# Four heads in one query or key tile of the local layers, rotary halves in two column blocks, regrouped by DMA

## The chip, the cores and the metric

The kernel runs on the 8 cores of one Trainium2 chip. Every core runs the same program on its own 256 tokens and the tokens ahead of them that they need; nothing is exchanged. The time is the device time of the slowest core in microseconds (us).

## The reference

Two blocks on a sequence of 2048 tokens of width 128: causal attention with 16 heads of 64, and then six local layers, which take a little more than half of the time. One local layer, for 16 heads:

```python
def attn_layer(x, Wqkv, qs, ksc, Wo):
    q, k, v = jnp.split(x @ Wqkv, 3, -1)          # per head: 64 columns
    q = l2norm(q) * qs
    k = l2norm(k) * ksc
    q = q * cos * scale + rotate_half(q) * sin * scale
    k = k * cos * inv + rotate_half(k) * sin * inv
    return local_attention(q, k, v) @ Wo          # windows of 32 keys back
for i in range(6):
    x = attn_layer(shift_tokens(x), Wqkv[i], ...) + x
    x = ffn_layer(shift_tokens(x), ln_g[i], ...) + x
```

`rotate_half` exchanges the two halves (32 values each) of a head and turns one sign. `l2norm` divides by the root of the sum of the 64 squares of a head.

## The kernel before

Activations are kept transposed: 128 features on the partitions, tokens on the columns. The local layers are `windowed_layers`. The tokens of a core are cut in two stretches `s` (early and late), and the heads in two groups `g` of eight, which gives 24 phases `(l, s, g)`, numbered p = 0 to 23. Each phase has one to three blocks of 66 to 96 queries, 50 blocks in all (`ITEMS2`, number j).

**Tiles.** Before a phase's scores its queries and keys are made in eight tiles (`TILES`), each of two heads and one role (query, i even, or key, i odd), 66 to 272 columns wide. For one tile:

- TensorE, `project` (L1199): two matmuls, with the weights (`shared_b`) and with the same weights with the halves of each head exchanged (`shared_a`, "turned", laid out on the host), to `left` and `right` in PSUM.
- ScalarE (L1114) squares `left`; TensorE, `squares` (L1206), sums them over each head with the matrix `pairones`; ScalarE takes logarithm and exponential (L1122, L1127), which gives one over the norm, `rnorm`.
- VectorE (L1347): two products `parts` of `left` and `right` with the rotary tables (`shared_c`) and a column of q or k scales. GpSimd (L1090) adds them to `rot`. VectorE, `rescale` (L1356), multiplies with `rnorm` and writes `qk`, where a head's 64 features stand on 64 partitions in a row.

`tile_stream` gives the order: `squares` two tiles behind `project`, `rescale` three behind. There are three buffers of each kind and two pairs of PSUM banks.

**Blocks.** A block does `scores` (mask matmuls L1230, then L1235 on `qk`), the row maximum and subtraction on VectorE (L1364, L1368), `exp` on ScalarE (L1134), the row sum on VectorE (L1374), the division on GpSimd (L1098), transposes (`turn`, L1244) and `weigh` (L1257). After a phase comes `output` (L1269), and after the second group of a stretch the feed-forward part, `mean` to `down` (L1279 to L1304), whose last step L1434 writes `xa`, the input of the next layer for this stretch.

**Order.** `layers_steps` writes one list of steps, and every engine walks it in this order and waits on semaphores. Each block has five slots; `fill` puts tile steps of the next phases into them, up to two phases ahead, but not before the `down` of the layer ahead for the same stretch (`may_stream`). So from layer 1 on eight tiles of a phase and some of the next come in one block right behind `down`. The first scores of a phase (k = 0) wait for `rescaled` of its last tile.

**Queues.** All DMAs go out on SP. `load_first` loads tables and the first layer's weights near the end of the causal part; `load(l)` loads a layer's weights (9 DMAs, 3.7 MB; `load(0)` and `load(1)` at the start, the others when the `down` of the late stretch two layers ahead has written `xa`). Nothing else uses SP in these layers. At the start GpSimd clears four buffers (L1073) and then signals `cleared`, for which VectorE waits ahead of its first step.

## Time and profile before

| | us |
|---|---|
| median of 3 runs | 1221.29 (1218.31 to 1298.82) |
| the profiled execution | 1218.8 |
| its span, slowest core (6) | 1217.0 |
| spans of the 8 cores | 1208.6 to 1217.0 |
| busy, whole span: TensorE, VectorE, ScalarE, GpSimd | 994.6, 814.4, 595.1, 460.6 |
| causal part | up to about 550 |
| local layers | about 550 to 1213 |

The longest of the three runs fell into a state in which one die's clock is lower; the rest is read from the other runs. A row of the timeline gives start, length, engine, line, operation, what is written and read, partitions x columns and, in brackets, how long the engine had been idle and who ended it. PE is TensorE, DVE VectorE, ACT ScalarE, POOL GpSimd, SPq the DMA issues of SP. The granted clock of TensorE is a share of 2.4 GHz.

### The profile page before, as it was taken

The numbers are of one execution on the slowest core, as the hardware profiler recorded it, in microseconds if no ns is written. First come the engines' busy times: TensorE is split into PE (matmuls) and PEld (weight loads), VectorE is DVE, ScalarE is ACT, GpSimd is POOL, SyncE is SP. The second block draws the span as 40 slices with busy tenths as digits, with TensorE's granted clock in tenths as the row PEclk, the third lists the DMA queues.
The fourth block names the chain that finished last, engine by engine and source line by source line (L and its number), as shares of the span: only waits on it lengthen the run. The fifth ranks groups of instructions, "written<-read, shape, count | busy, mean of one in ns | idle before, by whom it ended". The sixth has DMA issues, their size and how long they took to land. (4 is left out here: it accounts for less than half of the span.)

```text
span 1217.0 us, 17630 instructions; the slowest of 8 cores (1208.6 to 1217.0 us)
## 1 busy us (share of the span) xinstructions
PE 994.6 (82%) x5604; PEld 669.1 (55%) x5604; DVE 814.4 (67%) x1418; ACT 595.1 (49%) x1256; POOL 460.6 (38%) x466
## 2 busy tenths in 40 slices
PE   5659878988898789986798888888888888886875
PEld 2335436443554355534475766666676676674753
DVE  2856765677557745645677788788877767864572
ACT  3413323433343333434564767557676576564552
POOL 1214663367345725543342334233232332321230
PEclk9959889988998989997998999999999899877895
DMA  7173125312531252306000012004003002100000
GB/s 192 34 166 69 27 71 107 66 26 63 106 65 27 54 115 62 111 1 182 1 1 1 1 46 78 1 2 122 1 2 121 2 1 73 50 1 1 1 2 5
DMA packets 31579, 62.53 MB, mean 51 GB/s; under 512 B 7584, under 2 KB 17022, under 8 KB 27518
## 3 DMA queue, kind: packets, MB, share of 16 engines
q1 hardware_dynamic: 31488, 61.40, 20.3%
q8 instruction: 47, 0.77, 0.3%
q14 instruction: 44, 0.36, 0.1%
HBM read 29.79 MB, written 0.13 MB: 25 GB/s over the span
## 5 line engine op out<-in xcount | busy, mean ns | idle before, releaser
L421 ACT ACTIVATE pt<-ps 128x460 f32<-128x460 f32 (+3 forms) x256 | 128.6, 520 | 278.2 <-PE ps L545 230.4
L347 POOL TENSOR_TENSOR keysum<-pt,keysum 128x460 f32<-128x460 f32 (+3 forms) x160 | 181.8, 1136 | 115.7 <-ACT pt L421 103.0
L659 DVE TENSOR_REDUCE mpart<-ps 128x1 f32<-128x1024 f32 (+3 forms) x128 | 140.8, 1118 | 111.3 <-PE ps L519 88.9
L1090 POOL TENSOR_TENSOR rot<-parts 128x192 f32<-128x192 f32 (+6 forms) x192 | 113.4, 594 | 248.1 <-DVE qk L1356 125.9
L1347 DVE SCALAR_TENSOR_TENSOR parts<-ps,qkcols,shared_c 128x224 f32<-128x224 f32 (+12 forms) x384 | 140.4, 411 | 93.9 <-ACT square L1114 80.5
L1098 POOL TENSOR_TENSOR probs<-probs,rden_l 96x1024 f32<-96x1024 f32 (+4 forms) x50 | 86.7, 1735 | 180.4 <-DVE rden_l L1378 180.4
L544 PE MATMUL ps<-qx,kx 128*128 128x460 f32 (+3 forms) x256 | 118.1, 461 | 31.8 <-DVE qm L670 29.9
L1199 PE MATMUL ps<-xa,shared_b 128*128 128x224 f32 (+12 forms) x384 | 109.8, 371 | 37.9 <-DVE parts L1347 18.8
L563 PE MATMUL ps<-pt,vv 128*64 128x460 f32 (+3 forms) x512 | 117.4, 570 | 0.0
L1206 PE MATMUL ps<-square,pairones 128*128 128x224 f32 (+12 forms) x384 | 103.4, 354 | 2.6 <-DVEq L1390 1.3
L519 PE MATMUL ps<-kx,qx 128*128 128x512 f32 (+3 forms) x256 | 85.4, 420 | 23.1 <-DMA km<-shared_a 9.8
L1199 PE MATMUL ps<-xa,shared_a 128*128 128x224 f32 (+12 forms) x384 | 102.8, 352 | 0.0
L544 PEld LDWEIGHTS ps<-qx,kx 128*128 128x128 f32 x256 | 53.1, 208 | 90.3 <-issue 74.5
L1199 PEld LDWEIGHTS ps<-xa,shared_b 128*128 128x128 f32 x384 | 69.8, 208 | 56.5 <-DVE parts L1347 31.0
L545 PE MATMUL ps<-qm,km 66*128 66x460 f32 (+3 forms) x256 | 97.7, 382 | 0.0
L1127 ACT ACTIVATE rnorm<-logs,lncols 128x192 f32<-128x192 f32 (+6 forms) x192 | 87.2, 454 | 8.9 <-DVE qk L1356 2.9
L1114 ACT ACTIVATE square<-ps 128x192 f32<-128x192 f32 (+6 forms) x192 | 61.3, 319 | 50.1 <-PE ps L1199 48.3
L1356 DVE SCALAR_TENSOR_TENSOR qk<-rnorm,rot 128x192 f32<-128x192 f32 (+6 forms) x192 | 82.4, 450 | 4.5 <-ACT rnorm L1127 3.1
L1122 ACT ACTIVATE logs<-ps,lncols 128x192 f32<-128x192 f32 (+6 forms) x192 | 80.0, 417 | 6.6 <-PE ps L1206 3.7
L1206 PEld LDWEIGHTS ps<-square,pairones 128*128 128x128 f32 x384 | 69.7, 203 | 21.0 <-issue 12.7
L1199 PEld LDWEIGHTS ps<-xa,shared_a 128*128 128x128 f32 x384 | 74.8, 210 | 1.5
L1140 ACT ACTIVATE vb<-ps 128x512 f32<-128x512 f32 (+4 forms) x50 | 29.8, 597 | 83.4 <-PE ps L1214 83.3
(148 smaller groups left out, 1781.3 us busy)
## 6 DMA issues: line engine op xcount, KB each, us to landing
kx<-shared_a SPq DMA_DIRECT2D x24, 256.0 KB, 3.1
kx<-shared_b SPq DMA_DIRECT2D x24, 256.0 KB, 3.4
km<-shared_a SPq DMA_DIRECT2D x24, 256.0 KB, 4.0
shared_b<-in_Wqkv SPq DMA_DIRECT2D x6, 1024.0 KB, 6.7
shared_a<-in_turned SPq DMA_DIRECT2D x6, 1024.0 KB, 10.0
qx<-shared_c SPq DMA_DIRECT2D x64, 64.0 KB, 2.9
wv_l<-in_Wqkv SPq DMA_DIRECT2D x6, 512.0 KB, 11.3
wo_l<-in_Wo SPq DMA_DIRECT2D x6, 512.0 KB, 12.5
```

The source lines that it names most:

```text
L347: nc.gpsimd.tensor_tensor(out, new, old, ALU.mult if first else ALU.add).then_inc(summed[False], 1)
L421: nc.scalar.activation(pt[:, (KB * n + kb) % PT_BUFFERS, q], score_bank(x)[:, q], ACT.Exp, scale=DH ** -0.5).then_inc(pt_ready, 1)
L544: nc.tensor.matmul(bank[:, q0:CH], kx[u][:, keys], qx[u][:, q0:CH], start=True, stop=False)
L545: mm = nc.tensor.matmul(bank[:, q0:CH], km[u][:, keys], qm[u][:, q0:CH], start=False, stop=not own)
L563: nc.tensor.matmul(out_bank(h)[DH * half:DH * half + DH, q], vv[:, b, h % GROUP, :], pt[:, (KB * h + b) % PT_BUFFERS, q], start=b < 2, sto ...
L659: nc.vector.tensor_reduce(mpart[:, h % 2, i, k:k + 1], slot(n)[:, 0:k1 - k0], AX.X, ALU.max)\
L1090: nc.gpsimd.tensor_tensor(rot[:, tile_no(p, i) % TILE_BUFFERS, 0:cols], parts[:, t % TILE_BUFFERS, 0, 0:cols], parts[:, t % TILE_BUFFERS, ...
L1098: nc.gpsimd.tensor_tensor(buf, buf, rden[0:queries, j % 2, :].unsqueeze(2) .to_broadcast([queries, HEADS_AT_ONCE, keys]), ALU.mult).then_i ...
L1127: nc.scalar.activation(rnorm[:, tile_no(p, i) % TILE_BUFFERS, 0:cols], logs[:, 0:cols], ACT.Exp, scale=-0.5, bias=lncols[:, 2:3])\
L1199: mm = nc.tensor.matmul(out(use), w[:, l % 2, f:f + P], xa[l % 2][:, c0:c0 + cols], start=True, stop=True)
L1206: nc.tensor.matmul(side(n["side"])[:, 0:cols], pairones[:], square[:, tile_no(p, i) % TILE_BUFFERS, 0:cols], start=True, stop=True).then_i ...
L1347: ins = nc.vector.scalar_tensor_tensor(out=parts[:, t % TILE_BUFFERS, r, 0:cols], in0=src(use), scalar=qkcols[:, l % 2, k:k + 1], in1=tabl ...
```

## The change

A tile now has four heads of one role, so a phase has four tiles (i even query, i odd key; `QUADS` is two per phase), 96 in all. Its 128 partitions are the 32 first-half features of four heads in one column block and the 32 second-half features in another. The two projection matmuls of a tile give the two blocks; there are no turned weights any more, as the turned half is the other column block (`::-1` in the add).

- The weights of a layer come as 4 DMAs that gather pieces of 32 values (128 x 16 pieces each) into `shared_a`. `load(l)` has 10 DMAs.
- Rotary tables with the scale columns multiplied in are made on GpSimd (`make_tables`), eight of 511 columns for each layer: those of layer 0 at the start, ahead of the memsets, the others two at a time at the start of a phase. `shared_b` and a new tensor hold them for alternate layers. One more buffer, `halfrows` (2176 columns), is cleared at the start, and `load_first` has 15 DMAs of tables.
- ScalarE squares both blocks in one instruction, GpSimd adds the two squares to `norm2`, and TensorE makes one sum of squares per tile from it with `headones`.
- VectorE multiplies both blocks with a table in one instruction, GpSimd adds both blocks in one, and `rescale` writes both blocks to `halfrows`, with `rnorm` used twice.
- `tile_stream` has `squares` one tile behind `project` and `rescale` two behind, and `project` stands ahead of `squares`.
- SP moves each finished pair of query and key tiles with 8 DMAs (`move`), 32 partitions each, from `halfrows` to the rows of `qk` where the scores read a head's 64 features. The first scores of a phase wait for these DMAs (`moved`), and a `rescale` waits until the buffer it writes, two quads back, has been moved. SP now follows the list of steps: a later layer's `load` stands in it behind `down`, ahead of the moves of the phases that follow.

```diff
--- before.py
+++ after.py
...
+    for role in range(2):
+        for f in range(2):
+            split = io["Wqkv2"][l, :, role * INNER:(role + 1) * INNER].rearrange("d (h f e) -> d h f e", h=HEADS, f=2)
+            sp.dma_start(wqk[:, l % 2, 2 * role + f].rearrange("p (h e) -> p h e", h=HEADS), split[:, :, f, :]).then_inc(arrived, 16)
 def load_first(sp, io, keep):
...
-TILES = HEADS_AT_ONCE
+QUADS = HEADS_AT_ONCE // GROUP
+TILES = 2 * QUADS
...
-    for i in range(TILES + 3):
-        yield ([("squares", p, i - 2)] if 2 <= i < TILES + 2 else []) + ([("project", p, i)] if i < TILES else []) \
-            + ([("rescale", p, i - 3)] if i >= 3 else [])
+    for i in range(TILES + 2):
+        yield ([("project", p, i)] if i < TILES else []) + ([("squares", p, i - 1)] if 1 <= i < TILES + 1 else []) \
+            + ([("rescale", p, i - 2)] if i >= 2 else [])
...
+        l, s, g = PHASES[p]
+        if k == 0 and l + 1 < DEPTH:
+            steps += [("tables", l + 1, 2 * (2 * s + g) + f) for f in range(2)]
...
+        tables = [keep["shared_b"][:].rearrange("p (k f c) -> p k f c", k=4, f=2), sb("tables1", [P, 4, 2, CH])]
...
+        qk = sb("qk", [P, PHASE_BUFFERS, PAIRS // 2, 2, SPAN_MAX + WIN])
+        halfrows = sb("halfrows", [P, 2, 2, 2, SPAN_MAX + WIN])
+        square = sb("square", [P, 2, 2, SPAN_MAX + WIN])
+        norm2 = sb("norm2", [P, TILE_BUFFERS, SPAN_MAX + WIN])
...
+        parts = sb("parts", [P, TILE_BUFFERS, 2, 2, SPAN_MAX + WIN])
+        rot = sb("rot", [P, TILE_BUFFERS, 2, SPAN_MAX + WIN])
...
+        def halves(use):
+            w = PAIR_WIDTHS[use]
+            if use < TILES:
+                return ps[:, 4 * (use % 2):4 * (use % 2) + 2, 0:w]
+            return ps[:, 0:2, 0:w] if w > HALF_BANK else ps[:, use % 2, :].rearrange("p (f c) -> p f c", f=2)[:, :, 0:w]
...
-            for l in range(DEPTH):
-                if l >= 2:
-                    sp.wait_ge(xa_ready, 1 + 2 * (l - 1))
-                load(l)
+            def move(p, d):
+                quad, w = QUADS * p + d, tile_cols(p, 1)[1]
+                sp.wait_ge(rescaled, tile_no(p, 2 * d + 2))
+                if p >= PHASE_BUFFERS:
+                    sp.wait_ge(scores_full, sum(q <= p - PHASE_BUFFERS for q, _ in ITEMS2))
+                for r in range(GROUP):
+                    for f in range(2):
+                        row = DH * (r % 2) + HALF * f
+                        sp.dma_start(qk[row:row + HALF, p % PHASE_BUFFERS, 2 * d + r // 2, :, 0:w],
+                                     halfrows[HALF * r:HALF * r + HALF, quad % 2, :, f, 0:w]).then_inc(moved[quad % 2], 16)
+            load(0)
+            load(1)
+            for n, (kind, *args) in STEPS2:
+                if kind == "rescale" and args[1] % 2:
+                    move(args[0], args[1] // 2)
+                elif kind == "down" and args[1] == 1 and args[0] + 2 < DEPTH:
+                    sp.wait_ge(xa_ready, 1 + 2 * (args[0] + 1))
+                    load(args[0] + 2)
...
+            def make_tables(l, m):
+                role, turned_part = m // 4, m // 2 % 2
+                f = m % 2
+                if m == 0:
+                    if l == 0:
+                        gp.wait_ge(tables_in, 16 * TABLE_DMAS)
+                    if l >= 2:
+                        gp.wait_ge(rescaled, TILES * 4 * (l - 1))
+                nc.gpsimd.tensor_scalar(tables[l % 2][:, 2 * role + turned_part, f, 0:XCOLS - 1], raw_tables[:, 2 * role + turned_part, 0:XCOLS - 1],
+                                        qkcols[:, l, 2 * role + f:2 * role + f + 1], -1.0 if turned_part and f else 1.0, ALU.mult, ALU.mult)\
+                    .then_inc(tables_ready, 1)
+            for m in range(8):
+                make_tables(0, m)
+            for x in (xa[1], xb, gelu, hidden, halfrows):
...
-                    gp.wait_ge(pair_free[n["pair"] % 2], n["pair"] // 2 + 1)
                     t = tile_no(p, i)
+                    u = t % TILE_BUFFERS
+                    gp.wait_ge(squared, t + 1)
                     if t >= TILE_BUFFERS:
                         gp.wait_ge(rescaled, t - TILE_BUFFERS + 1)
-                    nc.gpsimd.tensor_tensor(rot[:, tile_no(p, i) % TILE_BUFFERS, 0:cols], parts[:, t % TILE_BUFFERS, 0, 0:cols], parts[:, t % TILE_BUFFERS, 1, 0:cols], ALU.add)\
-                        .then_inc(added, 1)
+                    nc.gpsimd.tensor_tensor(norm2[:, u, 0:cols], square[:, t % 2, 0, 0:cols], square[:, t % 2, 1, 0:cols], ALU.add).then_inc(norm2_ready, 1)
+                    gp.wait_ge(pair_free[n["pair"] % 2], n["pair"] // 2 + 1)
+                    nc.gpsimd.tensor_tensor(rot[:, u, :, 0:cols], parts[:, u, 0, :, 0:cols], parts[:, u, 1, ::-1, 0:cols], ALU.add).then_inc(added, 1)
+                elif kind == "tables":
+                    make_tables(*args)
...
+                    if t >= 2:
+                        act.wait_ge(norm2_ready, t - 2 + 1)
+                    nc.scalar.activation(square[:, t % 2, :, 0:cols], halves(n["pair"]), ACT.Square).then_inc(squared, 1)
...
-                    f = (i % 2) * INNER + (4 * g + i // 2) * P
+                    quad = (QUADS * g + i // 2) * P
                     wait_pair_free(pe, use)
-                    for out, w in ((left, wqk), (right, wturn)):
-                        mm = nc.tensor.matmul(out(use), w[:, l % 2, f:f + P], xa[l % 2][:, c0:c0 + cols], start=True, stop=True)
+                    for f in range(2):
+                        mm = nc.tensor.matmul(halves(use)[:, f, :], wqk[:, l % 2, i % 2 * 2 + f, quad:quad + P], xa[l % 2][:, c0:c0 + cols], start=True, stop=True)
...
-                    pe.wait_ge(squared, tile_no(p, i) + 1)
+                    pe.wait_ge(norm2_ready, tile_no(p, i) + 1)
...
-                        pe.wait_ge(rescaled, tile_no(p, TILES))
+                        for arrived in moved:
+                            pe.wait_ge(arrived, 16 * MOVE_DMAS * (p + 1))
...
-                    if i == 0:
-                        wait_weights(v, qk_in, QK_DMAS, l)
+                    v.wait_ge(tables_ready, 8 * l + 4 * (i % 2) + 4)
                     if t >= TILE_BUFFERS:
                         v.wait_ge(added, t - TILE_BUFFERS + 1)
                     v.wait_ge(squared, t + 1)
                     v.wait_ge(pair_full, use + 1)
-                    for r, src in ((0, left), (1, right)):
-                        k = 2 * (i % 2) + r
-                        ins = nc.vector.scalar_tensor_tensor(
-                            out=parts[:, t % TILE_BUFFERS, r, 0:cols], in0=src(use), scalar=qkcols[:, l % 2, k:k + 1],
-                            in1=tables[:, k, c0:c0 + cols], op0=ALU.mult, op1=ALU.mult)
+                    for r in range(2):
+                        ins = nc.vector.tensor_tensor(parts[:, t % TILE_BUFFERS, r, :, 0:cols], halves(use),
+                                                      tables[l % 2][:, 2 * (i % 2) + r, :, c0:c0 + cols], ALU.mult)
                     ins.then_inc(pair_free[use % 2], 1)
                 elif kind == "rescale":
                     p, i = args
                     cols = tile_cols(p, i)[1]
                     v.wait_ge(rnorm_ready, tile_no(p, i) + 1 + 1)
                     v.wait_ge(added, tile_no(p, i) + 1)
-                    nc.vector.scalar_tensor_tensor(out=qk[:, p % PHASE_BUFFERS, i, 0:cols], in0=rnorm[:, tile_no(p, i) % TILE_BUFFERS, 0:cols], scalar=1.0 / NORM_FLOOR,
-                                                   in1=rot[:, tile_no(p, i) % TILE_BUFFERS, 0:cols], op0=ALU.min, op1=ALU.mult).then_inc(rescaled, 1)
+                    quad = QUADS * p + i // 2
+                    if quad >= 2:
+                        v.wait_ge(moved[quad % 2], 16 * MOVE_DMAS * (quad // 2))
+                    nc.vector.scalar_tensor_tensor(out=halfrows[:, quad % 2, i % 2, :, 0:cols],
+                                                   in0=rnorm[:, tile_no(p, i) % TILE_BUFFERS, 0:cols].unsqueeze(1).to_broadcast([P, 2, cols]), scalar=1.0 / NORM_FLOOR,
+                                                   in1=rot[:, tile_no(p, i) % TILE_BUFFERS, :, 0:cols], op0=ALU.min, op1=ALU.mult).then_inc(rescaled, 1)
...
```

The order on SP, for the stretch from the loads of layer 3 to those of layer 4. Before (the weights of a layer, then the next layer's):

```order
L154 DMA qkcols<-in_qkcols 128x4
L155 DMA shared_b<-in_Wqkv 128x2048
L156 DMA shared_a<-in_turned 128x2048
L1055 DMA wv_l<-in_Wqkv 128x1024
L1056 DMA wo_l<-in_Wo 128x8x128
L1057 DMA w<-in_W 128x682
L1058 DMA w<-in_W 128x2x128
L1059 DMA w<-in_W 85x128
L1060 DMA ffcols<-in_ffcols 128x9
L154 DMA qkcols<-in_qkcols 128x4
L155 DMA shared_b<-in_Wqkv 128x2048
```

After. The rows `qk<-halfrows` are the moves (partitions x query and key x columns), the row `128x16x32` the query and key weights:

```order
L156 DMA shared_a<-in_Wqkv 128x16x32 x4
L1074 DMA wv_l<-in_Wqkv 128x1024
L1075 DMA wo_l<-in_Wo 128x8x128
L1076 DMA w<-in_W 128x682
L1077 DMA w<-in_W 128x2x128
L1078 DMA w<-in_W 85x128
L1079 DMA ffcols<-in_ffcols 128x9
L1090 DMA qk<-halfrows 32x2x224 x32
L1090 DMA qk<-halfrows 32x2x168 x32
L156 DMA shared_a<-in_Wqkv 128x16x32 x4
```

Between two layers' weights SP had nothing, and now has 64 DMAs, 16 for each of four phases; the rows of the scale columns, of `in_Wqkv` for `shared_b` and of `in_turned` are one row of four DMAs now.

The order on TensorE from the `down` of layer 1's late stretch (L1304, after it L1362) to the first scores of phase 10 (mask matmuls L1230, after it L1288). Before, the last twelve rows of the stretch:

```order
L1244 MATMUL ps<-ident,probs 116x84 x4
L1199 MATMUL ps<-xa,shared_b 128x192
L1199 MATMUL ps<-xa,shared_a 128x192
L1199 MATMUL ps<-xa,shared_b 128x224
L1199 MATMUL ps<-xa,shared_a 128x224
L1206 MATMUL ps<-square,pairones 128x192
L1199 MATMUL ps<-xa,shared_b 128x192
L1199 MATMUL ps<-xa,shared_a 128x192
L1206 MATMUL ps<-square,pairones 128x224
L1199 MATMUL ps<-xa,shared_b 128x224
L1199 MATMUL ps<-xa,shared_a 128x224
L1230 MATMUL ps<-maskqb,identb 96x512 x2
```

After, its last twelve rows, which reach back to the second tile of the burst:

```order
L1263 MATMUL ps<-norm,headones 128x192
L1256 MATMUL ps<-xa,shared_a 128x192 x2
L1263 MATMUL ps<-norm,headones 128x224
L1256 MATMUL ps<-xa,shared_a 128x224 x2
L1263 MATMUL ps<-norm,headones 128x192
L1263 MATMUL ps<-norm,headones 128x224
L1327 MATMUL ps<-aoT_l,wo_l 128x168 x4
L1302 MATMUL ps<-ident,probs 116x84 x4
L1256 MATMUL ps<-xa,shared_a 128x192 x2
L1256 MATMUL ps<-xa,shared_a 128x224 x2
L1263 MATMUL ps<-norm,headones 128x192
L1288 MATMUL ps<-maskqb,identb 96x512 x2
```

Ahead of the mask matmuls stand now two tiles and one sum of squares of phase 11, where four tiles of two heads and two sums stood; and the burst of phase 10 has four tiles instead of eight.

The order on GpSimd at the start of the local layers, before:

```order
L1068 UNCONDITIONAL_BRANCH
L1073 MEMSET xa 128x513
L1073 MEMSET xb 128x513
L1073 MEMSET gelu 128x720
L1073 MEMSET hidden 128x720
L1075 CAST identb<-ident 128x128
L1077 CAST maskqb<-maskq 96x2560
```

and after, where the row `ISA` loads code for the new kind of instruction:

```order
L1102 UNCONDITIONAL_BRANCH
L1116 ISA
L1116 TENSOR_SCALAR shared_b<-shared_c,qkcols 128x512 x8
L1123 MEMSET xa 128x513
L1123 MEMSET xb 128x513
L1123 MEMSET gelu 128x720
L1123 MEMSET hidden 128x720
L1123 MEMSET halfrows 128x2176
L1125 CAST identb<-ident 128x128
L1127 CAST maskqb<-maskq 96x2560
```

The eight table products and the memset of `halfrows` stand ahead of what the other engines wait for.

## Rows read from the trace of the kernel before

**Rows 1.** The head of the page of the kernel before

```profile
span 1217.0 us, 17630 instructions; the slowest of 8 cores (1208.6 to 1217.0 us)
```

**Rows 2.** Windows: length, busy (count) PE PEld DVE ACT POOL, clock, DMA share, GB/s

```profile
555.00:1213.00 658.00, 540.03 (x3810) 419.37 (x3808) 472.83 (x992) 394.50 (x900) 201.99 (x243) 0.90 0.10 31
```

**Rows 3.** Timeline of VectorE, four starts of the row maximum, layers 1 and 2

```profile
827.84 1.11 DVE L1364 TENSOR_REDUCE negmax<-ps 84x8 f32<-84x928 f32 x1
...
849.76 1.21 DVE L1364 TENSOR_REDUCE negmax<-ps 96x8 f32<-96x1024 f32 x1
...
861.22 1.21 DVE L1364 TENSOR_REDUCE negmax<-ps 96x8 f32<-96x1024 f32 x1
...
870.13 1.22 DVE L1364 TENSOR_REDUCE negmax<-ps 96x8 f32<-96x1024 f32 x1
```

**Rows 4.** Timeline of TensorE and VectorE in the burst of phase 10

```profile
830.91 0.59 PE L1199 MATMUL ps<-xa,shared_b 128*128 128x192 f32 x2 [1.41 <-DVE xa L1434]
...
848.03 0.60 PE L1230 MATMUL ps<-maskqb,identb 96*96 96x512 bf16 x2
...
836.55 0.35 DVE L1356 SCALAR_TENSOR_TENSOR qk<-rnorm,rot 128x192 f32<-128x192 f32 x1
...
841.29 1.69 DVE L1356 SCALAR_TENSOR_TENSOR qk<-rnorm,rot 128x192 f32<-128x192 f32 x4
```

**Rows 5.** Group of instructions, the page: busy us, mean ns, idle before

```profile
L1199 PE MATMUL ps<-xa,shared_b 128*128 128x224 f32 (+12 forms) x384 | 109.8, 371 | 37.9 <-DVE parts L1347 18.8
```

**Rows 6.** Groups of instructions by form, from 555 us on

```profile
L1347 DVE SCALAR_TENSOR_TENSOR parts<-ps,qkcols,shared_c 128x192 f32<-128x192 f32 x96 | 35.6, 412 | 25.2 <-ACT square L1114 22.1 <-POOL rot L1090 1.7 <-issue 1.2
...
L1090 POOL TENSOR_TENSOR rot<-parts 128x192 f32<-128x192 f32 x48 | 28.8, 599 | 91.5 <-DVE parts L1347 64.2 <-DVE qk L1356 27.2
...
L1347 DVE SCALAR_TENSOR_TENSOR parts<-ps,qkcols,shared_c 128x272 f32<-128x272 f32 x16 | 7.3, 497 | 6.1 <-ACT square L1114 6.1
...
L1090 POOL TENSOR_TENSOR rot<-parts 128x272 f32<-128x272 f32 x8 | 6.1, 768 | 11.3 <-DVE qk L1356 8.2 <-DVE parts L1347 3.1
```

**Rows 7.** Timeline of SP; landing of L307; L163 with ns min/median/max

```profile
130.35 0.59 SPq L307 DMA_DIRECT2D kx<-shared_b  x1
130.99 0.59 SPq L307 DMA_DIRECT2D km<-shared_a  x1
...
DMA to landing us min/median/max: 1.9/2.0/2.8
...
L163 SPq DMA_DIRECT2D shared_c<-in_rope x4: 432/432/438, 489.6 to 491.0; - x4
```

**Rows 8.** Timeline of SP, first and last weight load of layer 3

```profile
830.89 0.33 SPq L154 DMA_DIRECT2D qkcols<-in_qkcols  x1
...
840.88 0.69 SPq L1060 DMA_DIRECT2D ffcols<-in_ffcols  x1
```

**Rows 9.** Timeline of TensorE, burst start and first scores of phase 22

```profile
1128.75 1.01 PE L1199 MATMUL ps<-xa,shared_b 128*128 128x192 f32 x2 [0.94 <-DVE xa L1434]
...
1142.63 0.63 PE L1230 MATMUL ps<-maskqb,identb 96*96 96x512 bf16 x2 [1.86 <-DVE qk L1356]
```

**Rows 10.** Timeline, start of the local layers; group of the cast L1077

```profile
552.02 0.70 POOL L1073 MEMSET hidden<- 128x720 f32 x1
...
552.93 0.66 DVE L1395 TENSOR_TENSOR center<-x1T,ps 128x480 f32<-128x480 f32 x1 [1.64 <-POOL hidden L1073]
...
559.78 1.14 PE L1199 MATMUL ps<-xa,shared_b 128*128 128x240 f32 x2 [3.48 <-issue]
...
574.99 0.54 PE L1230 MATMUL ps<-maskqb,identb 80*80 80x448 bf16 x2 [2.27 <-DVE qk L1356]
...
L1077 POOL CAST maskqb<-maskq 96x2560 bf16<-96x2560 f32 x1 | 2.3, 2317 | 2.5 <-DMA maskq<-in_windows 2.5
```

**Rows 11.** Timeline of VectorE and GpSimd around 868 us

```profile
868.00 1.81 DVE L1403 TENSOR_TENSOR center<-center,rstd_l 128x168 f32<-128x168 f32 x1 [0.35 <-ACT rstd_l L1172]
...
867.73 1.89 POOL L1098 TENSOR_TENSOR probs<-probs,rden_l 96x1024 f32<-96x1024 f32 x1 [5.92 <-DVE rden_l L1378]
```

46 lines of the change are left out of this document (23 added, 23 removed).

## The prediction

> **What bounds the kernel now.** I read the page's head first: the slowest core spans 1217.0 us [rows 1]. The table of windows then splits it: the local layers run from about 555 to 1213 us and keep TensorE busy for 540 of 658 us, VectorE 473, ScalarE 395, GpSimd 202 [rows 2]. No engine is full. So I went on to the timeline of each engine over one stretch of 50 us that repeats for every half layer from layer 1 on. The starts of the row maximum L1364 (one a block) show it: 827.84, 849.76, 861.22, 870.13 [rows 3], steps of 21.9, 11.5 and 8.9 us; the fourth, from 870.13 to the next block, is about as long as the third. The long step is the one in which the last half layer's `down` arrives and the schedule puts all eight tiles of the next phase and four of the one after into one block. I call the eight the burst. The gains of the change lie there, so I ask what stands on its path.
>
> In the burst TensorE starts the first projection at 830.91 and reaches the scores of the new phase (mask matmul L1230) at 848.03, 17.1 us later [rows 4]. The first rescale lands at 836.55, 5.6 us after the start, the last four start at 841.29 and end at 842.98, 12.1 us after it [rows 4]. TensorE has about 5 us of other work (output, transposes, four tiles of the next phase; the change leaves two of twice the heads) between the last rescale and the scores, which today hides nothing, as `qk` is written in place.
>
> **The change, part by part.** *Removed.* 192 tiles become 96, each with the same two projection matmuls and one sum of squares: half of the 768 rows of L1199 at 0.37 us each [rows 5], and half of the sums L1206. On VectorE the product pass costs 412 ns at 192 columns and 497 at 272, so 1.06 ns a column over 209 ns fixed [rows 6]. Two blocks in one pass are 616 ns at 384 columns instead of two passes of 412. The rescale goes from two of 0.35 us [rows 4] to one of about 0.55. ScalarE halves its logarithms and exponentials and is not the bound.
>
> *Added on GpSimd.* The add `rot` is 599 ns at 192 columns and 768 at 272, 2.1 ns a column [rows 6]: 1.0 us at 384. Each tile has a new add `norm2` of 0.6 us, and the sum of squares on TensorE now waits for it, with one tile of lead instead of two. I walk a burst of four new tiles from these: projections 0.8 us each, square 0.5, `norm2` 0.6, matmul 0.5, logarithm and exponential 0.9, product 1.1, `rot` 1.0, rescale 0.55, GpSimd alternating `norm2` and `rot`. It puts the second rescale (the first group of four heads complete) at 9.2 us after the start and the fourth at 11. Eight old tiles took 12.1. So the burst itself gains only 1 us: it turns from a TensorE chain into a GpSimd and VectorE chain.
>
> *Added on SP: the moves.* Each group of four heads needs 8 DMAs of 32 partitions, 16 a phase, 384 in all, on one queue. The nearest row is L307 of the causal part, also 32 partitions from SBUF to SBUF: 130.35 to 130.99 is 0.64 us from one to the next, and landing takes 2.0 us [rows 7]. From below, DMAs over 128 partitions are 0.43 us each [rows 7]. I take 0.63, as shape and queue agree. The first group is ready at 9.2, its moves leave from 9.4 on, and the sixteenth, the last of the second group, at 9.4 + 15 x 0.63 = 18.85, and it lands at 20.85. The scores started at 17.1, so they start 3.7 us later. The work that hid the last rescale no longer covers the queue. At 0.43 us the end is at 9.4 + 15 x 0.43 + 2.0 = 17.85, only 0.75 late. Behind the scores on TensorE stand the value projection and every later matmul; VectorE's next step is their maximum.
>
> Where it strikes, phase by phase:
> - Phases 4, 8, 12, 16 (a burst, no weight load ahead): 4 x 3.7 = 15 us.
> - Phases 10, 14, 18: SP first issues the weights of a later layer, today from 830.89 until 840.88 + 0.69 [rows 8], 10.7 us after the burst starts, so the first move leaves at 11 to 12 instead of 9.4: 3 x 5.7 = 17 us.
> - Last layer: phase 22 has nothing between burst and scores, 1128.75 to 1142.63 = 13.9 us [rows 9] against 20.8: 6.9. Phases 21 and 23 are prepared within the block ahead (8.9 us, [rows 3]): their last rescale comes some 5.5 us into it, and 7 x 0.63 + 2.0 = 6.4 more make 11.9, about 3 late each. Together 13 us.
> - Entry. VectorE waits for `cleared`, now behind eight table products and the memset of `halfrows`. No GpSimd tensor_scalar stands in the trace. A cast is 0.9 ns a column (2317 ns for 2560, [rows 10]), so 0.5 us for 511 columns from below; the two-input add at 2.1 ns a column gives 1.3 from above. I take 0.8, as it has one wide input: 6.4 us for eight. The memset is 0.70 us for 720 columns [rows 10], about 1.9 for 2176. GpSimd also loads code once there, which the order shows as a row of its own and the trace does not price; I add 2 us (0 to 6). Today VectorE's first step starts at 552.93, right behind the memset at 552.02 [rows 10]. So all moves back by 10 us. The first burst, 559.78 to 574.99 = 15.2 us [rows 10], becomes 23 (wider tiles: second rescale at 11, 16 moves, landing): 8 more. Together 18 us.
>
> *Gains that stay.* In layer 0's first phases tiles are spread over the blocks and the moves have blocks to hide in: 12 new tiles, 0.65 us less VectorE time each by rows 4 and 6 (1.14 + 0.55 against 2 x 0.81 + 2 x 0.35): 8 us. The second phase of each of nine pairs loses its tail of small rescales and some TensorE time: 1.5 us each, 13 us. Phases 6 and 7, also spread: 3 us. The moves of these second phases have 9 to 20 us and are hidden; if they weren't, each would cost up to 7 us.
>
> Sum: 15 + 17 + 13 + 18 - 8 - 13 - 3 = +39 us. The profiled execution took 1218.8 us, its span 1217.0 plus 1.8, and lies 2.5 us under the median of 1221.3. 1218.8 + 39 = 1258 us.
>
> **The rivals.** *Moves issue faster.* DMAs of this shape may go out at 0.43 us [rows 7]. Nine exposures of 16 moves (phases 0, 4, 8, 10, 12, 14, 16, 18, 22) give back 15 x 0.2 = 3.0 us each, two of 8 half of it: 30 us, 1228 us. For it: nothing in those rows says what sets 0.59 against 0.43. Against: every 32-partition row of L307 has 0.59.
>
> *Faster than before, by hidden moves.* If the moves leave early enough that scores(p) never waits, the terms of 15, 17, 13 and 8 of the entry go: 1205. It also needs new tiles at 2.0 us apiece rather than 2.3 (GpSimd not on the path), 96 x 0.3 = 29 less: 1176. It decides when issue falls under (17.1 - 9.4 - 2.0)/15 = 0.38 us, below any row of SP's SBUF moves.
>
> *The weight load is the stall.* Query and key weights now arrive as 4 DMAs of 128 x 16 pieces of 128 bytes, 8192 pieces a layer, where rows of 8 KB came before. Bytes fall by 1 MB, so from below the load is shorter than today. From above, if pieces cost what a load's time per piece is now, SP's queue is held well past 10.7 us. With 10 us more in front of phases 10, 14 and 18 it is 1288. The Trainium skill, page "DMA: Bandwidth & Descriptors", section Specifications, asks for 512 bytes or more in a transfer for line rate; no row here is for 128 bytes.
>
> *GpSimd becomes the bound.* At 868.00 VectorE's product of two SBUF tensors takes 1.81 us and ends at 869.81, just after the GpSimd operation of 867.73 to 869.62 [rows 11]; by the rate of [rows 6] the same step would be near 0.4. So a VectorE step with two SBUF inputs waits while GpSimd works. The rescale is such a step. GpSimd now works 1.6 us of every tile instead of 2 x 0.6 = 1.2, plus two table products a phase. If some 40 of the 96 rescales on a path each wait out one add of 1.0 us beyond what I walked, the sum is 35 higher: 1293. The Trainium skill, page "SBUF — State Buffer", section Who interferes with whom, states the same: the pair of ports is locked for a whole instruction, and the later comer waits. The trace agrees: 1.81 us.
>
> **How the numbers follow.** Forecast 0.56 (its own range 1242 to 1276), faster issue 0.17, hidden moves 0.07, weight load 0.12, GpSimd 0.08. The time is that of the first. The range leaves out the hidden moves and half of the two dear cases' ends: 1222 to 1295. Two per cent of 1221.3 is 24.4 us, about what this measurement tells from no change: slower starts at 1245.7. Slower: nearly all of the forecast, the two dear rivals and a little of faster issue, 0.74. Same: the rest of faster issue, edges of the forecast, 0.20. Faster: 0.06.
>
> **What would show it.** SP's timeline: issue distance of the `qk<-halfrows` rows (0.63). Waits: L1288 (masks) waiting for the DMA of `halfrows`, 10 times and more, 3 to 8 us each. Starts of the row maximum (today's L1364): the long step stays at 22 to 28 us instead of falling. VectorE's first step of the layers at about 563. It would be wrong if the moves go out at under 0.5 us, if the tiles' walk in the burst is off by 2 us (9 x 2 = 18), or if the second phases of each pair also gain more than 1.5 us.

## The result and the profile after

The changed kernel took 1352.46 us in the median of four runs (1326.83 to 1378.27), the kernel before 1219.8 us in the median of its four beside it. In two of the four the cores of one die ran at a visibly lower clock; the undisturbed two are at 1327, and they are what is compared. Their ratio to before is 1.089, 95% interval 1.084 to 1.093: **slower by 9%**, some 108 us. The forecast was 1258 us, +39, with a range to 1295. In what follows each kernel's time is its ratio times 1219 us, the undisturbed time of before, so that kernels of different chips can be set side by side.

The head of the page of the changed kernel (span; busy time, share and instructions of each engine):

```profile
span 1325.0 us, 15983 instructions; the slowest of 8 cores (1312.6 to 1325.0 us)
...
PE 952.5 (72%) x5028; PEld 601.4 (45%) x5028; DVE 781.7 (59%) x1135; ACT 512.8 (39%) x968; POOL 546.0 (41%) x515
```

The span is 1325.0 us where it was 1217.0 [rows 1]. Windows of the local layers (length, busy time and count of PE, PEld, DVE, ACT, POOL, granted clock, DMA share, GB/s):

```profile
544.00:1325.00 781.00, 506.75 (x3238) 357.47 (x3238) 441.62 (x716) 314.31 (x614) 289.53 (x297) 0.77 0.21 46
```

The layers begin at 544.45 in this trace, at 550.4 in that of before, so 780.6 us to the end of the span stand against 666.6; the window of [rows 2] is the inner 658 of these. Over the whole 666.6 us TensorE was busy for 542 us and now is for 507, VectorE 475 and 442, ScalarE 396 and 314: the work that the change wanted to remove is gone. GpSimd has 290 instead of 205. The granted clock of TensorE, a mean over its two levels of 2.4 and 1.2 GHz, is 0.77 where it was 0.90.

The burst of phase 10 once more, timeline of VectorE, TensorE and SyncE's queue (start, length, engine, line, operation, count, idle time before it and what ended it; the first row of SPq is the query and key weights of a later layer, the second the end of that layer's load):

```profile
868.13 1.11 DVE L1427 TENSOR_REDUCE negmax<-ps 84x8 f32<-84x928 f32 x1
...
871.21 2.36 PE L1256 MATMUL ps<-xa,shared_a 128*128 128x192 f32 x6 [1.41 <-DVE xa L1497]
...
880.02 2.57 DVE L1418 SCALAR_TENSOR_TENSOR halfrows<-rnorm,rot 128x448 f32<-128x448 f32 x3
...
871.18 5.59 SPq L156 DMA_DIRECT2D shared_a<-in_Wqkv  x4
...
883.11 0.47 SPq L1079 DMA_DIRECT2D ffcols<-in_ffcols  x1
...
883.69 10.23 SPq L1090 DMA_DIRECT2D qk<-halfrows  x16
...
895.39 1.06 PE L1288 MATMUL ps<-maskqb,identb 96*96 96x512 bf16 x2 [7.46 <-issue]
...
898.45 1.22 DVE L1427 TENSOR_REDUCE negmax<-ps 96x8 f32<-96x1024 f32 x1 [11.41 <-PE ps L1293]
```

The projection of the burst starts at 871.21, the scores' mask at 895.39, 24.2 us later, where it was 17.1 [rows 4]; the last rescale is done at 882.59. SyncE is held by that layer's weights from 871.18 until 883.11 + 0.47 = 883.58, although the second rescale, for which the first move waits, was done at about 880.6; only then come 16 moves of 10.23 us in all. TensorE is idle for 7.46 us ahead of the mask. The step from one row maximum to the next is 30.3 us where it was 21.9 [rows 3]. These 16 moves, each 597 ns long, start 0.64 us apart:

```profile
L1090 SPq DMA_DIRECT2D qk<-halfrows x16: 586/597/605, 883.7 to 893.3; - x16
...
DMA to landing us min/median/max: 1.9/2.1/4.4
```

The second phase of a pair, which has its tiles prepared within the block ahead of it, waits as well. Phase 9, same columns:

```profile
841.85 1.81 DVE L1418 SCALAR_TENSOR_TENSOR halfrows<-rnorm,rot 128x400 f32<-128x400 f32 x2
...
842.44 11.33 SPq L1090 DMA_DIRECT2D qk<-halfrows  x16
...
844.85 0.56 DVE L1418 SCALAR_TENSOR_TENSOR halfrows<-rnorm,rot 128x400 f32<-128x400 f32 x1
...
855.25 0.97 PE L1288 MATMUL ps<-maskqb,identb 84*84 84x464 bf16 x2 [4.44 <-issue]
```

The last rescale ends at 845.41; the 16 moves run from 842.44 to 853.77, and the mask starts at 855.25 after 4.44 us of idle TensorE. In the kernel before the scores waited for the rescale itself, with no DMA in between.

The entry, where memset, VectorE's first step, the first burst and its mask answer to [rows 10], and the table products and moves are new:

```profile
544.65 5.36 POOL L1116 TENSOR_SCALAR shared_b<-shared_c,qkcols 128x512 f32<-128x512 f32 x8 [8.45 <-POOLq L172]
...
552.16 1.91 POOL L1123 MEMSET halfrows<- 128x2176 f32 x1
...
554.28 0.66 DVE L1458 TENSOR_TENSOR center<-x1T,ps 128x480 f32<-128x480 f32 x1 [8.14 <-POOL halfrows L1123]
...
561.13 3.42 PE L1256 MATMUL ps<-xa,shared_a 128*128 128x240 f32 x8 [3.48 <-issue]
...
571.85 10.29 SPq L1090 DMA_DIRECT2D qk<-halfrows  x16
...
583.70 0.94 PE L1288 MATMUL ps<-maskqb,identb 80*80 80x448 bf16 x2 [11.68 <-DMA qk<-halfrows]
```

From TensorE's first projection to the first mask it is 22.6 us (15.2 before), and VectorE waits 8.14 us for the memset of `halfrows`. From the start of the layers to the mask it is 39.3 us, and was 24.6.

Groups of instructions of the whole trace (busy us, mean ns | idle of the engine before them, what ended it). It is here that the cause shows which the prediction did not have:

```profile
L1271 PE MATMUL ps<-wv_l,xa 128*128 128x512 f32 (+4 forms) x100 | 79.2, 886 | 0.0
...
L1418 DVE SCALAR_TENSOR_TENSOR halfrows<-rnorm,rot 128x384 f32<-128x384 f32 (+6 forms) x96 | 78.5, 843 | 2.0 <-ACT rnorm L1184 1.7 <-DVE xb L1389 0.2
L1293 PE MATMUL ps<-qk 64*96 64x128 f32 (+4 forms) x800 | 75.3, 350 | 0.0
L1263 PE MATMUL ps<-norm,headones 128*128 128x192 f32 (+6 forms) x192 | 64.5, 424 | 76.7 <-POOL norm L1141 76.4
...
L1288 PE MATMUL ps<-maskqb,identb 96*96 96x512 bf16 (+4 forms) x100 | 38.7, 479 | 97.5 <-issue 85.8 <-DMA qk<-halfrows 11.7
```

TensorE is idle for 97.5 us ahead of the masks L1288 (4.1 in the kernel before), and for 76.7 us ahead of the sums of squares L1263, where it waits for GpSimd's `norm2` (2.6 before, when there was none). And the matmuls behind these waits are slower: the scores L1293 take 350 ns in the mean (291 before), the value projections L1271 886 ns (698 before), at the same shapes.

### The profile page after: what moved, and what is told of

The parts are those of the page before. It is cut to its first block and busy times, and to the rows that moved or that the text cites. A ratio compares the mean times of both kernels' runs of the same rounds, so it can differ in the third digit from the quotient of the medians.

```text
span 1325.0 us, 15983 instructions; the slowest of 8 cores (1312.6 to 1325.0 us)
## 1 busy us (share of the span) xinstructions
PE 952.5 (72%) x5028; PEld 601.4 (45%) x5028; DVE 781.7 (59%) x1135; ACT 512.8 (39%) x968; POOL 546.0 (41%) x515
## 5 line engine op out<-in xcount | busy, mean ns | idle before, releaser
L1427 DVE TENSOR_REDUCE negmax<-ps 96x8 f32<-96x1024 f32 (+4 forms) x50 | 55.8, 1115 | 147.7 <-PE ps L1293 147.5
L1141 POOL TENSOR_TENSOR norm<-square 128x192 f32<-128x192 f32 (+6 forms) x96 | 58.0, 604 | 185.6 <-ACT square L1171 185.5
L1263 PE MATMUL ps<-norm,headones 128*128 128x192 f32 (+6 forms) x192 | 64.5, 424 | 76.7 <-POOL norm L1141 76.4
L1143 POOL TENSOR_TENSOR rot<-parts 128x384 f32<-128x384 f32 (+6 forms) x96 | 105.8, 1102 | 27.1 <-DVE parts L1407 26.7
L1288 PE MATMUL ps<-maskqb,identb 96*96 96x512 bf16 (+4 forms) x100 | 38.7, 479 | 97.5 <-issue 85.8
L1263 PEld LDWEIGHTS ps<-norm,headones 128*128 128x128 f32 x192 | 37.9, 234 | 98.8 <-POOL norm L1141 95.7
L1418 DVE SCALAR_TENSOR_TENSOR halfrows<-rnorm,rot 128x384 f32<-128x384 f32 (+6 forms) x96 | 78.5, 843 | 2.0 <-ACT rnorm L1184 1.7
L1271 PE MATMUL ps<-wv_l,xa 128*128 128x512 f32 (+4 forms) x100 | 79.2, 886 | 0.0
L1293 PE MATMUL ps<-qk 64*96 64x128 f32 (+4 forms) x800 | 75.3, 350 | 0.0
L1293 PEld LDWEIGHTS ps<-qk 64*96 64x96 f32 (+4 forms) x800 | 61.4, 210 | 27.4 <-issue 27.4
```

Source lines behind the costliest of these rows:

```text
L1143: nc.gpsimd.tensor_tensor(rot[:, u, :, 0:cols], parts[:, u, 0, :, 0:cols], parts[:, u, 1, ::-1, 0:cols], ALU.add).then_inc(added, 1)
L1263: nc.tensor.matmul(side(n["side"])[:, 0:cols], headones[:], norm2[:, tile_no(p, i) % TILE_BUFFERS, 0:cols], start=True, stop=True).then_in ...
L1293: mm = nc.tensor.matmul(banks[0:queries, r, c, 0:keys], qk[rows, p % PHASE_BUFFERS, c, 0, q0:q0 + queries], qk[rows, p % PHASE_BUFFERS, c, ...
```

## The experiments

Theory A, with which I began: SyncE's serial issue of the moves delays the first scores of *both* phases of a pair, and the idle time then costs clock. Theory B: GpSimd's new addition and the longer chain through it. Theory C: the weight load in pieces of 128 bytes. All edits below are against the changed kernel unless it says otherwise, and are shown shortened. The kernels without moves and those that move 64 or 128 rows at once (e1, e2, e5, e6, e8, e11, e17, e18) put rows of `qk` in the wrong places, so their scores are of wrong rows and only their times are of use; the others give the whole result.

A kernel's time holds the causal part too, which the edits leave alone. So I also read the local layers by themselves: from VectorE's memset of `means` at their start to the end, in the mean of the eight cores of each trace. That is 665 us in the kernel before and 771 in the changed one.

**1. No moves (e1).**

```diff
-    nc.vector.scalar_tensor_tensor(out=halfrows[:, quad % 2, i % 2, :, 0:cols],
+    nc.vector.scalar_tensor_tensor(out=qk[:, p % PHASE_BUFFERS, 2 * (i // 2):2 * (i // 2) + 2, i % 2, 0:cols],
...
-    for arrived in moved:
-        pe.wait_ge(arrived, 16 * MOVE_DMAS * (p + 1))
+    pe.wait_ge(rescaled, tile_no(p, TILES))
```

SyncE issues no moves, and a rescale no longer waits for a buffer to be moved.

> All 384 moves are left out: VectorE's rescale writes halfrows' content straight into qk and the scores wait for the rescale (each 64 rows then hold halves of two heads, so the scores are those of wrong rows; counts and sizes of all other work are unchanged). Theory A (SyncE's serial issue of 16 moves a phase at 0.64 us, plus 2.0 us of landing, delays the first scores of both phases of a pair, and TensorE then runs at its lower clock for a while): 1225 to 1250 us, and the granted clock of the local part back from 0.77 to about 0.88. Theory B (GpSimd's extra sum of squares and the longer chain square, norm2, headones, rescale are what costs): at least 1295. Theory C (the weight load in pieces of 128 bytes): 1285 to 1310.

Ratio 1.007 (1.002 to 1.011), 1227 us. Theory A's number; the moves cost 100 us (106 by the local layers, which take 665). Its clock is not: the granted clock of the local layers is 0.83, not 0.88. And with all moves gone the local layers are as long as before, not shorter. The groups say what is left:

```profile
L1267 PE MATMUL ps<-norm,headones 128*128 128x192 f32 (+6 forms) x192 | 63.3, 417 | 76.2 <-POOL norm L1145 76.0
...
L1295 PE MATMUL ps<-maskqb,identb 96*96 96x512 bf16 (+4 forms) x100 | 33.6, 423 | 4.1 <-DVE qk L1425 4.1
```

The masks no longer wait (4.1 us), the sums L1267 still do: 76.2 us. I took that at first for a wait that something else covered.

**2. Half the moves, same bytes (e2).** Four moves of 64 rows a quad, `qk[64f:64f+64] <- halfrows[64f:64f+64]`, instead of eight of 32.

> The same bytes in half as many moves: 4 moves of 64 rows a quad instead of 8 of 32 (rows land in the wrong places, so the scores are those of wrong rows). Theory A: SyncE is done 5.1 us sooner in each phase; with 7 bursts, 9 second phases and the entry that is 50 to 75 us, 1252 to 1280 in all. If bytes or elements of under 512 bytes set the time of the moves rather than their issue: 1318 to 1330. Theory B and C: 1320 to 1330.

1.033 (1.024 to 1.041), 1259 us, in theory A's range. Half the issues give back 68 of the 100 us that the moves cost, at equal bytes: the number of moves counts. TensorE's idle time ahead of the masks is 33.3 us.

**3. Only the first, only the second phases (e5, e6).** As in e1, but only where g is 1 (e5) or where g is 0 (e6).

> Moves only in the first phase of each pair (g = 0: entry and bursts, 192 moves); the second phases write qk directly, as the run without moves does in all phases (their scores are of wrong rows). The blocks of the two traces gave the first blocks of the bursts, the entry and the last layer some 60 us of the loss and the blocks of the second phases about 30. If the two add and the step of my prediction that called the second phases' moves hidden is the one that failed: 1280 to 1300. If the second phases' moves are hidden, as I had it, and all of the loss is in the first phases: 1315 to 1330.

> The other half: moves only in the second phase of each pair, the first phases write qk directly (scores of wrong rows there). Theory A with both stalls: 1255 to 1275, that is 30 to 45 us above the run without moves. If the second phases' moves are hidden, as the prediction had it: 1225 to 1235.

e5 1.061 (1.059 to 1.064), 1294 us; e6 1.036 (1.033 to 1.039), 1262 us. Above the 1227 without moves the first phases' moves cost 67 us and the second phases' 35; together 102, as all of them did (67 and 43 by the local layers). So the moves of the second phases are not hidden.

**4. A second queue (e3, e10).** e3 gives rows r = 1 and 3 of each quad to ScalarE, at the same place of its order as on SyncE.

> The same 16 moves a phase, 8 issued by SyncE and 8 by ScalarE at the same place of its order. Theory A: the issue takes 5.1 us instead of 10.3, and what ScalarE spends on 8 issues (about 5 us) is hidden in the bursts, where it waits, but delays an exp in the second phases: 1265 to 1295. If the 16 transfer engines or a shared resource set the distance of 0.64 us: 1320 to 1335, with each queue at 1.28 us a move. If ScalarE's own time decides: above 1330.

1.103 (1.095 to 1.110), 1344 us: slower than the changed kernel, the third case, though the queue did what theory A wanted (25.1 us of idle time ahead of the masks). ScalarE's half of a burst, and two groups of the same kernel:

```profile
L1195 ACTq DMA_DIRECT2D qk<-halfrows x8: 596/624/1438, 865.7 to 872.7; - x8
```

```profile
L1429 DVE SCALAR_TENSOR_TENSOR halfrows<-rnorm,rot 128x384 f32<-128x384 f32 (+6 forms) x96 | 79.1, 843 | 44.9 <-ACT rnorm L1184 44.6 <-DVE xb L1400 0.2
...
L1313 PE MATMUL ps<-ident,probs 96*128 96x96 f32 (+4 forms) x400 | 52.7, 260 | 53.1 <-ACT probsT L1227 49.9 <-POOL probs L1152 3.2
```

SyncE's eight of that burst have a median of 597 ns and span the same 7 us (in each queue one took 1.4 or 1.7 us): two queues go in parallel, nothing shared sets the 0.64 us. But ScalarE waits in its order for the rescale of the tile pair before it can go on to the norms of the next, so VectorE's rescales now wait 44.6 us for `rnorm` (1.7 in the changed kernel) and the transposes 49.9 us for ScalarE's copies (13.3). e10 moves a share of 4 of the 16 moves to the end of the tiles, adds the norm of experiment 5, and has GpSimd's memsets ahead of the tables:

> A candidate, result whole: as e9, and the last 4 of a phase's 16 moves are issued by ScalarE, once, after its last step of the tile walk (e3 had its wait between the tiles, and it delayed the norms), and GpSimd clears its buffers ahead of layer 0's tables. Theory A (issue is serial on one queue, 0.64 us a move): the last move is issued 2.5 us sooner in each phase, about 20 waits, 50 us, and 5 us at the entry: 1200 to 1225. If ScalarE's wait and its 4 issues delay an exp in the second phases as much as they give: 1245 to 1265.

1.068 (1.062 to 1.074), 1302 us, above both cases and the same as without the second queue (e9, 1303), although the memsets should have helped as well. A second phase shows a price that could take up the gain:

```profile
843.47 2.57 ACTq L1190 DMA_DIRECT2D qk<-halfrows  x4
...
846.15 0.60 ACT L1203 ACTIVATE vb<-ps 116x512 f32<-116x512 f32 x1 [5.12 <-issue]
```

ScalarE copies the values at 846.15 after 5.12 us in which it waited for the last rescale and issued 4 moves; what SyncE is spared, the block ahead pays. That this equals the gain was not measured.

**5. The norm on TensorE (e8, e9).** GpSimd's `norm2` is left out, and TensorE adds the two column blocks by accumulating:

```diff
-    nc.gpsimd.tensor_tensor(norm2[:, u, 0:cols], square[:, t % 2, 0, 0:cols], square[:, t % 2, 1, 0:cols], ALU.add)
...
-    nc.tensor.matmul(side(...), headones[:], norm2[:, ...], start=True, stop=True)
+    for f in range(2):
+        nc.tensor.matmul(side(...), headones[:], square[:, t % 2, f, 0:cols], start=f == 0, stop=f == 1)
```

e8 has it on top of e1, without moves, e9 on the changed kernel with its 16 moves.

> The run without moves, and GpSimd's sum of two squares (L1141, 58 us, 96 of them) is left to TensorE: two accumulating headones matmuls a tile instead of one. Theory B (the chain square, norm2 on GpSimd, headones holds the first scores): 5 to 15 us below the run without moves, 1212 to 1222, and PE L1263's idle 76 us before POOL norm is gone. If that wait is covered: equal to it within 4 us, 1223 to 1231. If the 96 extra matmuls on TensorE cost more than the wait: above 1231.

> The changed kernel with one part altered and a result that is whole: GpSimd's sum of two squares (L1141) is gone and TensorE adds the two column blocks with two accumulating headones matmuls. If the 75 us that this gave without moves are a cost of their own (TensorE stands in its order behind GpSimd in the second phases): 1245 to 1262. If it only mattered where no moves were in the way: 1290 to 1325.

e8: 0.945 (0.943 to 0.948), 1152 us. This is below every case that I had written down: 75 us under e1 (67 by the local layers, 599 against 665), and 5% faster than before, though with scores of wrong rows. The timelines of e1 and of e8, the same burst (phase 16), show why. First e1:

```profile
1010.88 1.93 DVE L1425 SCALAR_TENSOR_TENSOR qk<-rnorm,rot 128x328 f32<-128x328 f32 x3
...
1012.53 1.20 PE L1260 MATMUL ps<-xa,shared_a 128*128 128x132 f32 x8
...
1015.12 1.89 POOL L1156 TENSOR_TENSOR probs<-probs,rden_l 96x1024 f32<-96x1024 f32 x1 [3.01 <-DVE rden_l L1449]
1016.98 0.46 POOL L1145 TENSOR_TENSOR norm<-square 128x132 f32<-128x132 f32 x1
...
1017.49 0.81 PE L1267 MATMUL ps<-norm,headones 128*128 128x132 f32 x2 [3.75 <-POOL norm L1145]
...
1018.09 0.86 PE L1295 MATMUL ps<-maskqb,identb 66*66 66x392 bf16 x2
```

TensorE has done the projections of the next phase's first two tiles (1012.53) and in its order comes their sum of squares. GpSimd has that phase's `norm2` behind the divide of the running block, which itself waits for `rden` until 1015.12; so `norm2` comes at 1016.98, TensorE's L1267 at 1017.49 after 3.75 us idle, and only behind it the mask of the *present* phase, at 1018.09, 5.3 us after the last rescale (1012.8). Of the 76 us of idle time ahead of the sums in e1, 45 us are 14 waits like this one, with a divide just ahead of the `norm2`. Another 24 us are 28 short waits within the tiles, where GpSimd's `rot` of the tile before stands ahead, and 7.5 us wait for ScalarE's square. Now e8:

```profile
943.72 1.94 DVE L1422 SCALAR_TENSOR_TENSOR qk<-rnorm,rot 128x328 f32<-128x328 f32 x3
...
945.04 1.20 PE L1255 MATMUL ps<-xa,shared_a 128*128 128x132 f32 x8
...
946.16 0.72 PE L1263 MATMUL ps<-square,headones 128*128 128x132 f32 x4
...
946.72 0.50 PE L1292 MATMUL ps<-maskqb,identb 66*66 66x392 bf16 x2
```

The last rescale ends at 945.66 and the mask starts at 946.72, 1.1 us later, as TensorE waits only for ScalarE's square. In groups:

```profile
L1263 PE MATMUL ps<-square,headones 128*128 128x224 f32 (+12 forms) x384 | 91.1, 366 | 6.6 <-ACT square L1170 6.1
...
L1297 PE MATMUL ps<-qk 64*96 64x128 f32 (+4 forms) x800 | 59.2, 294 | 0.0
...
L1292 PE MATMUL ps<-maskqb,identb 96*96 96x512 bf16 (+4 forms) x100 | 31.0, 394 | 6.2 <-DVE qk L1422 6.2
```

Idle 6.6 us ahead of the sums instead of 76, masks 6.2, scores at 294 ns (331 in e1) and, in the same list, value projections at 692 (848): 96 more sums of squares on the engine that is busiest, and 75 us less.

e9, the same edit with the moves: 1.069 (1.062 to 1.076), 1303 us, only 24 under the changed kernel. Its masks:

```profile
L1285 PE MATMUL ps<-maskqb,identb 96*96 96x512 bf16 (+4 forms) x100 | 36.3, 453 | 134.4 <-issue 121.7 <-DMA qk<-halfrows 12.7
```

Their idle time went from 97.5 to 134.4 us. Of the 72 us that the norm's wait gave up, the wait for the moves took 37.

**6. Fewer moves, with and without that norm (e13, e14, e17, e18).** e13 sends both quads of a phase in one move (order of the pairs in `qk` changed to match, 8 moves a phase, all of them behind the phase's last rescale), e17 sends 4 of 128 rows, two behind each pair of tiles; e14 and e18 add the norm on TensorE.

```diff
-    sp.wait_ge(rescaled, tile_no(p, 2 * d + 2))
+    sp.wait_ge(rescaled, tile_no(p, TILES))
...
-            sp.dma_start(qk[row:row + HALF, p % PHASE_BUFFERS, 2 * d + r // 2, :, 0:w],
-                         halfrows[HALF * r:HALF * r + HALF, quad % 2, :, f, 0:w]).then_inc(moved[quad % 2], 16)
+            sp.dma_start(qk[row:row + HALF, p % PHASE_BUFFERS, r // 2 * 2:r // 2 * 2 + 2, :, 0:w],
+                         halfrows[HALF * r:HALF * r + HALF, :, :, f, 0:w]).then_inc(moved[0], 16)
```

> The changed kernel, result whole, with both quads of a phase in one move for each of the 8 groups of 32 rows (8 moves a phase of twice the bytes, issued after the phase's last rescale instead of 8 after each quad). If the number of issues on SyncE sets the wait: a first phase ends its wait some 3.3 us sooner (10.3 us of issues from the second rescale become 5.1 us from the fourth, 1.7 us later), 5 us where weights stand ahead, a second phase about 1 us: 1275 to 1295 in all. If bytes in pieces of about 1 KB set it: 1320 to 1330.

> As e13, with the norm's sum on TensorE. The norm on TensorE gave 75 us without moves and 14 with 16 of them. My reading: before the first scores of a pair TensorE stands in its order before the next phase's norms, behind GpSimd's divide and tables, and this wait lies side by side with that for the moves, so that only the longer one counts. Then with 8 moves it should give more than with 16: 20 to 40 us below e13, 1245 to 1265. If the gain depends on no moves at all: 10 to 15 us below e13.

> The changed kernel with 4 moves a phase of 128 rows each, same bytes (rows land in the wrong places, so the scores are of wrong rows). In the run without moves the mask of a first phase waited until 5 us behind the last rescale for GpSimd's norm of the next phase; 2 moves behind the last rescale with 2.3 us of landing end 3.5 us behind it. If the two waits lie side by side and the longer one counts, the moves are covered: 1227 to 1240, against 1227 without moves. If waits add: 1250 to 1265.

> As e17 with the norm's sum on TensorE. Side by side: with the norm's wait gone the 3.5 us of the moves come to light, some 25 us over 24 phases above the 1152 without moves: 1165 to 1190, so the norm gives 50 to 65 us here where it gave about 25 with 8 and with 16 moves. If what it gives with moves is 25 whatever their number: 1202 to 1215.

e13 1.058 (1.055 to 1.060), e14 1.036 (1.032 to 1.039), e17 1.022 (1.011 to 1.034), e18 0.993 (0.988 to 0.997): whether e17 is more than 2% slower than before is not clear, and e18 is within 2% of it. The masks' rows of e13 and of e18, the ends of that series:

```profile
L1287 PE MATMUL ps<-maskqb,identb 96*96 96x512 bf16 (+4 forms) x100 | 37.4, 465 | 60.9 <-DMA qk<-halfrows 60.9
```

```profile
L1283 PE MATMUL ps<-maskqb,identb 96*96 96x512 bf16 (+4 forms) x100 | 33.7, 424 | 54.5 <-issue 47.7 <-DMA qk<-halfrows 6.8
```

Read in the same two rows of its list (masks, and L1263 or its like), each of nine kernels has (all in us; the column of local layers is the mean of eight cores):

| moves a phase | norm summed by | time | local layers | idle ahead of masks | idle ahead of sums | both |
|---|---|---|---|---|---|---|
| 16 | GpSimd (the change) | 1327 | 771 | 97.5 | 76.7 | 174 |
| 16 | TensorE (e9) | 1303 | 752 | 134.4 | 4.3 | 139 |
| 8, at the end | GpSimd (e13) | 1289 | 735 | 60.9 | 75.7 | 137 |
| 8, at the end | TensorE (e14) | 1263 | 704 | 94.2 | 4.3 | 99 |
| 8, by pairs | GpSimd (e2) | 1259 | 700 | 33.3 | 78.0 | 111 |
| 4, by pairs | GpSimd (e17) | 1246 | 688 | 26.5 | 74.5 | 101 |
| 4, by pairs | TensorE (e18) | 1210 | 656 | 54.5 | 4.3 | 59 |
| 0 | GpSimd (e1) | 1227 | 665 | 4.1 | 76.2 | 80 |
| 0 | TensorE (e8) | 1152 | 599 | 6.2 | 6.6 | 13 |

From the last row to the first the idle time rises by 161 us and the time by 175. e2 and e13 have the same number of moves and the same bytes and differ by 30 us and by 28 us of idle time ahead of the masks: e2 sends its first four as soon as the second tile is ready, e13 waits for the fourth. That this is the whole difference was not tested, as e2 also moves 64 rows at once and e13 32. Taking the norm from GpSimd removes some 70 us of one wait in every pair of rows, and lets the other grow by 37, 33 and 28 us wherever there are moves: in a first phase the two lie side by side ahead of the same mask, and only the longer counts. In the burst of phase 10 of the changed kernel TensorE stands 3.60 us for the norm and then 7.46 for the moves; without the first it would only stand longer in the second, as e9's rows show for the sum of the phases. The norm on TensorE gives 24, 26 and 36 us with 16, 8 and 4 moves, 75 without (19, 31, 32 and 67 by the local layers). My first cases for e17 and e18 missed: I had thought that 4 moves end inside the norm's wait. The 26.5 us of e17 show that they don't in all phases; e17 came out between its two cases, with a wide interval, and e18 in its second.

Four moves of 128 rows go out no faster than those of 32, and land a little later:

```profile
L1088 SPq DMA_DIRECT2D qk<-halfrows x96: 593/617/1592, 589.6 to 1206.1; - x96
...
DMA to landing us min/median/max: 2.1/2.4/5.8
```

**7. Does the clock cost by itself? (e4, e12)** TensorE runs extra mask matmuls into the score banks, overwritten by the real ones, between the last rescale and the wait for the moves: 24 a phase in e4, 8 a phase on top of e9 in e12.

> Everything of the changed kernel, and TensorE runs 24 extra mask matmuls into the score banks (overwritten by the real mask with start) between the last rescale and the wait for the moves of each phase, so that it is busy while SyncE issues. Theory A with the clock as a second cost: the matmuls behind the wait keep the full clock, scores L1293 fall from 350 ns towards 291, the granted clock of the local part rises from 0.77 to 0.85 or more, and the time falls by 20 to 40 us to 1287 to 1307. If the clock is only a sign of the idle time and costs nothing: 1325 to 1335. If the extra matmuls themselves stand in the way in the second phases: 1335 to 1350.

> As e9 with 8 extra mask matmuls a phase (about 0.47 us each, 3.8 us, less than the wait in a burst) between the last rescale and the wait for the moves, result whole. If the lower clock behind the idle waits costs time by itself: 8 to 20 us below e9, score matmuls nearer to 291 ns than e9's. If it costs nothing: equal to e9 within 4 us. If the extra matmuls overrun the short waits of the second phases: above e9 by up to 20 us.

e4: 1.127 (1.121 to 1.132), 1373 us, above all three cases. 24 were too many: 471 ns each is 11.3 us a phase, longer than most waits. Its groups:

```profile
L1286 PE MATMUL ps<-maskqb,identb 96*96 96x512 bf16 (+4 forms) x576 | 169.1, 471 | 4.2 <-DVE halfrows L1421 4.2
...
L1296 PE MATMUL ps<-qk 64*96 64x128 f32 (+4 forms) x800 | 62.8, 308 | 0.0
```

Scores 308 ns instead of 350. Summed over the 26 blocks that are not first in their phase, steps of the row maximum are 270.1 us in e4 and 281.3 in the changed kernel: 11 us less with the same work. e12 came out at 1303 us, equal to e9, which is its case of a clock that costs nothing: its scores take 315 ns against e9's 326, and its masks are still idle for 88.9 us. So the clock behind the waits is lower and the matmuls there slower, some 10 us in the one place where it could be read, but no run got time back by keeping TensorE busy. What the clock costs as a whole stays open.

**8. The weight load (e11).** On top of e8, whole rows of 2 KB instead of pieces of 128 bytes.

> As the run without moves with the norm on TensorE (1152), with the query and key weights loaded in whole rows of 2 KB instead of pieces of 128 bytes (columns in the wrong order, so the projections are of wrong columns). Theory C (the weight load in small pieces stalls something): 1125 to 1145. If the load is ahead of its use: equal within 4 us, 1148 to 1156.

0.946 (0.940 to 0.952), 1154 us, as e8. Without moves the pieces cost nothing that can be measured. But neither kernel has moves, and what the pieces do is hold SyncE's queue. The four loads of each layer, e8 and then e11 (ns, least, median and most):

```profile
L156 SPq DMA_DIRECT2D shared_a<-in_Wqkv x24: 372/1596/3772, 493.8 to 979.2; - x24
...
L156 SPq DMA_DIRECT2D shared_a<-in_Wqkv x24: 327/432/585, 509.1 to 992.3; - x24
```

In the changed kernel the weights stand ahead of the moves in three bursts (phases 10, 14, 18). They hold the queue there for 12.4, 11.3 and 11.7 us, and the first move leaves about 3 us after its rescale in each. In the same three places of e11 the load takes 6.3 to 7.4 us, and would be over before the second rescale, which is done 8.4 to 9.4 us behind the start. So whole rows would give back some 9 us of the 108, by my estimate from these rows; no kernel with moves was run with them.

**9. Further versions with a whole result (e7, e15, e16).** e15 is e14 with half of the moves of the first phases issued by ScalarE and the memsets ahead of the tables. e7 has no moves: `qk` keeps the four-head layout, and a head's scores are two accumulating matmuls of 32 rows, 16 a block instead of 8, with a wait between the row groups that share a score bank. e16 is e7 with the norm on TensorE and the memsets first.

```diff
-    for c in range(4): for r in range(2):
-        nc.tensor.matmul(banks[..., r, c, ...], qk[DH * r:DH * r + DH, buf, c, 0, ...], qk[DH * r:DH * r + DH, buf, c, 1, ...], stop=c == 3)
+    for e in range(2):
+        for d in range(QUADS): for f in range(2): for r in (e, 2 + e):
+            mm = nc.tensor.matmul(banks[..., r // 2, 2 * d + r % 2, ...], qk[HALF * r:HALF * r + HALF, buf, d, 0, f, ...],
+                                  qk[HALF * r:HALF * r + HALF, buf, d, 1, f, ...], stop=e == 1 and d == 1 and f == 1)
+        if e == 0: mm.then_inc(half_scored, 1); pe.wait_ge(half_scored, j + 1)
```

> No moves at all and a result that is whole: qk keeps four heads of 32 rows in two column blocks, and a head's scores are two accumulating matmuls of 32 rows (16 a block instead of 8, with one wait between the rows that share a score bank). Theory A: the 100 us of the moves go, and 8 more score matmuls and loads a block (350 ns each by the changed kernel's row, two side by side, about 1.2 us a block over 50 blocks) come back: 1270 to 1300. If row groups overlap so well that the extra matmuls are nearly free: 1235 to 1255, still not below before. If the 32-row form is slow: above 1320.

> Candidate, result whole: as e14, in the first phases 4 of the 8 moves issued by ScalarE (in the second phases none, since there ScalarE's 4 issues stood in front of the next block's work), GpSimd's buffers cleared ahead of the tables. 2.5 us in each of 12 first phases and 5 us at the entry: 1212 to 1235, about as fast as before at best.

> Candidate, result whole: no moves, scores in two matmuls of 32 rows a head (as e7), norm on TensorE, buffers cleared first. If the parts add as the runs so far gave them (1324 less 75 less 5): 1240 to 1250. If the 8 extra score matmuls a block were partly hidden behind the wait for GpSimd's norm: 1255 to 1290.

e7: 1.087 (1.083 to 1.092), 1325 us, 98 more than e1 and in its last case. e15: 1.040 (1.035 to 1.044), 1268 us, above its range and no better than e14; the sums of squares now wait 34.5 us for ScalarE's squares, where e14 has 3.3.

e16: **0.984 (0.981 to 0.986), 1199 us**: 10% under the changed kernel and 1.6% under before. That is clear of the interval but less than the 2% that counts as a change here; the local layers have 645 us where before had 665. It is the only kernel with a whole result below before. It is also 126 us under e7 where I had added up 80. Its groups, and ahead of them e7's scores:

```profile
L1280 PE MATMUL ps<-qk 32*96 32x128 f32 (+4 forms) x1600 | 151.0, 349 | 3.3
```

```profile
L1277 PE MATMUL ps<-qk 32*96 32x128 f32 (+4 forms) x1600 | 120.2, 296 | 3.4
...
L1254 PE MATMUL ps<-wv_l,xa 128*128 128x512 f32 (+4 forms) x100 | 67.1, 758 | 0.0
```

The 1600 score matmuls take 296 ns instead of 349, the value projections 758 where e7 has 974, and the granted clock of the profiled cores rises from between 0.81 and 0.84 to between 0.88 and 0.89. The wait between the row groups costs 14.9 us over 50 blocks by the waits of its line in e16 (17.0 in e7). The Trainium skill, page "TensorEngine Tiling (Array Packing)", section Gotcha 1: PSUM Pressure, has the rule behind that wait: row tiles that work at once may not use one PSUM bank. No run here left the wait out.

## Why the prediction was right or wrong

The change was slower, as forecast, and the bursts were one place of it. The size was not: +108 us against +39, and 1327 lies above the range. Two steps failed in their mechanism and one group of terms was too small. In the forecast's own terms the moves were to cost 15 + 17 + 13 + 8 = 53 us and everything else to give 14. By e1 they cost 100, and everything else costs 8.

| | forecast | measured |
|---|---|---|
| moves of the first phases (15 + 17 + 8 and phase 22) | 47 | 67 (e5) |
| moves of the second phases (21 and 23) | 6 | 35 (e6) |
| the rest (entry 10, gains 24) | -14 | +8 (e1) |

- **"The moves of these second phases have 9 to 20 us and are hidden."** This step failed, 29 us. Only what comes behind the readiness of the rows can hide them. In phase 9 TensorE has 5.4 us of other work, short waits included, between the last rescale and the mask, and there are 8.4 us of issues still to go and the landing of the last. I had costed an edit at nothing by the length of the block, not by the time from the last piece's readiness to its use.
- **Gains of 8, 13 and 3 us.** These failed too, 22 us. I walked the tiles of a burst alone and never asked where the *next* phase's `norm2` stands in GpSimd's order: behind a divide that waits for the running block. (The 8 also takes 1.14 us for a tile's two products, which the same text has at 0.616 each; in phase 10 they took 1.02 at 384 columns.) I named the new dependence ("the sum of squares on TensorE now waits for it") and priced it only inside the burst. Taking it away gives 75 us without moves (e8), and then the layout is 67 us faster than before, at 1152 beyond the 1176 of the rival "faster by hidden moves". Some 45 of the 76 us of idle time in front of it are the divides, the rest short waits within the tiles.
- **The burst, phases 10, 14, 18 (5.7 each).** Right in mechanism. The walk held: in phase 10 the second rescale is done 9.4 us after the start (9.2 foreseen) and the last at 11.4 (11). But the first move left at 12.5, not at 11 to 12, and from projection to mask it is 24.2 us, 22.8 foreseen. The three steps of the row maximum that hold these bursts grew by 22.6 us together against 17. **Phases 4, 8, 12, 16 (3.7 each):** 20.8 against 15. **Phase 22:** 9.6 against 6.9. Each term is a quarter or more too small; the steps hold the lower clock too, which the sum left out.
- **Issue of the moves, 0.63 us each, 2.0 us to land.** Right: 0.64 apart, 2.1 in the median of that burst. The rival at 0.43 us had no part in it: even moves of 128 rows take 0.62.
- **Entry, 18 us.** First step to first mask grew by 14.6. The eight table products took 5.36 us (6.4 foreseen), the memset 1.91 (1.9). The 2 us for loading GpSimd's code are shown by no run: the two rows at L1116 that prepare GpSimd for the new operation take 11 ns each.
- **Rival "GpSimd becomes the bound".** It had the right engine and, for most of the time, the wrong mechanism: the loss was TensorE standing in its order. (Its sum is off too: 40 adds of 1.0 us are 40 and not 35.) But the wait that I meant is there. Of the 24 rescales of 384 columns in the changed kernel ten take 0.54 to 0.63 us and twelve 1.48 to 1.65; the third of phase 10, from 880.57, takes 1.49 while GpSimd's `rot` runs from 880.18 to 881.64. Over the shortest of the same width all 96 together take some 29 us longer. In the kernel before the 192 rescales do so by 22 us, so the change adds 7, and in e8 it is 26 with no `norm2`. How much of it lies on the path was not separated.
- **Rival "the weight load is the stall".** Not as I put it: the load holds the queue for 11.3 to 12.4 us in those bursts where it was 10.7, not 10 more. e11 shows no cost without moves. With moves it is part of the bursts' terms, some 9 us by the estimate above.

So of 108 us the moves take 100 (67 in first phases, 35 in second), and the norm's wait takes up what the layout gains.

## What to carry to other kernels

A transfer or a sum is hidden only by work that lies between the readiness of its last input and its first use. Among moves of equal total bytes the number of issues on the queue counts there, and so does when the first can leave (e2 against e13). When a dependence on another engine is new, look at what stands ahead of the producer in *its* order and behind the consumer in the other's: an addition of 0.6 us on the least busy engine cost 75 us, and twice the matmuls on the busiest one were cheaper. Two waits ahead of one instruction are not additive; remove them together before judging either.

## What the runs showed of the hardware

- A DMA from SBUF to SBUF takes SyncE 0.60 to 0.62 us to issue whether it moves 32, 64 or 128 rows (medians 597, 607, 617 ns), and 2.0 to 2.4 us to land in the median. The Trainium skill, page "SBUF — State Buffer", section on the DMA setup-cost knee, states that about 2 us of a transfer don't depend on its size; the trace agrees.
- A DMA from HBM of 128 x 16 pieces of 128 bytes holds SyncE's queue for 1.60 us in the median (e8), the same bytes in rows of 2 KB for 0.43 us (e11).
- SyncE's and ScalarE's queues issue side by side, 0.60 and 0.62 us each in the median at the same time (e3).
- VectorE's rescale of two SBUF operands, 384 columns, takes 0.54 to 0.63 us in ten of 24 cases of the changed kernel and 1.48 to 1.65 us in twelve; the long one in phase 10 lies beside a GpSimd addition of 1.46 us.
- Kernels with more idle time of TensorE have the lower clock: mean granted clock of the local layers 0.89 in e8 (13 us idle ahead of masks and sums), 0.83 in e1 (80), 0.79 in e9 (139) and 0.77 in the changed kernel (174), and the same score matmul takes 294, 331, 326 and 350 ns.
- GpSimd scales 511 fp32 columns by two scalars in 0.69 us in the median (5.36 us for the first eight; the longest one took 1.65).
